# Routed experts: inner width split 112 and 64 instead of 88 and 88, with five down products per block

### Which function is being tuned?

```python
probs = jax.nn.softmax(x @ gate_w.T, axis=-1)
routing_weights, selected = jax.lax.top_k(probs, TOP_K)      # TOP_K = 2, then normalised
...
g = jnp.einsum('nh,eih->nei', x, expert_gate)
u = jnp.einsum('nh,eih->nei', x, expert_up)
y = jnp.einsum('nei,ehi->neh', jax.nn.silu(g) * u, expert_down)
out = out + jnp.einsum('neh,ne->nh', y, combine)
```

### Which lines change?

The inner width is cut at 112 instead of 88. Of the last 64 inner values, the high half stays in partitions 0 to 63 and the low half goes to partitions 64 to 127 of the same tile. The down weights of these 64 rows are loaded twice, into partitions 0 to 63 and 64 to 127. One product of 128 rows then gives high x high and low x high of this part together. VectorE's subtraction for the low half becomes two operations of 128 columns. TensorE waits for the low half ahead of the fourth product instead of the first. The loads of the down weights become three per expert instead of one.

```diff
-IH = I // 2
+IA = 112
+IB = I - IA
...
-            return w[0:IH, e * EX_W + GU_W + hl * 2 * D:e * EX_W + GU_W + (hl + 1) * 2 * D]
+            return w[:, e * EX_W + GU_W + hl * 2 * D:e * EX_W + GU_W + (hl + 1) * 2 * D]
...
-            loads.append(down_t[s:s + I, :].rearrange("(i p) o -> p i o", p=IH))
+            loads.append(down_t[s:s + I, :])
...
-            return 16 * (KD if is_gu(i) else 1)
+            return 16 * (KD if is_gu(i) else 3 if is_dn(i) else 1)
...
+                elif is_dn(i):
+                    sp.dma_start(to[:, 0:D], loads[i][0:P]).then_inc(l_pc[i], 16)
+                    for a in range(2):
+                        sp.dma_start(to[a * IB:(a + 1) * IB, D:2 * D], loads[i][IA:I]).then_inc(l_pc[i], 16)
...
-                    nc.scalar.copy(hT[0:IH, j % 2, 0], bank[0:IH, 4 + j % 2, 0:2 * P].rearrange("p (i n) -> p i n", i=2)
+                    nc.scalar.copy(hT[0:IA, j % 2, 0], bank[0:IA, 4 + j % 2, 0:2 * P].rearrange("p (i n) -> p i n", i=2)
                                    ).then_inc(x_hh, 1)
...
                 def h_low(j):
                     dve.wait_ge(x_hh, f * NBK + j + 1)
-                    nc.vector.tensor_tensor(hT[0:IH, j % 2, 1], bank[0:IH, 4 + j % 2, 0:2 * P].rearrange("p (i n) -> p i n", i=2),
-                                            hT[0:IH, j % 2, 0].bitcast(F32), ALU.subtract).then_inc(x_hl, 1)
+                    nc.vector.tensor_tensor(hT[0:IA, j % 2, 1, 0], bank[0:IA, 4 + j % 2, 0:P],
+                                            hT[0:IA, j % 2, 0, 0].bitcast(F32), ALU.subtract)
+                    nc.vector.tensor_tensor(hT[IB:P, j % 2, 0, 1], bank[0:IB, 4 + j % 2, P:2 * P],
+                                            hT[0:IB, j % 2, 0, 1].bitcast(F32), ALU.subtract).then_inc(x_hl, 1)
...
                     for i in range(2):
-                        ins = nc.tensor.matmul(bank[0:IH, 4 + j % 2, i * P:(i + 1) * P], hx[:, j % 2, i * IH:(i + 1) * IH],
-                                               ident, start=True, stop=True, is_transpose=True)
+                        n = (IA, IB)[i]
+                        ins = nc.tensor.matmul(bank[0:n, 4 + j % 2, i * P:(i + 1) * P], hx[:, j % 2, i * IA:i * IA + n], ident,
+                                               start=True, stop=True, is_transpose=True)
                     ins.then_inc(x_th, 1)
 
                 def down(j, w):
                     pe.wait_ge(x_hh, f * NBK + j + 1)
-                    pe.wait_ge(x_hl, f * NBK + j + 1)
                     if j >= 2:
                         pe.wait_ge(x_y, f * NBK + j - 1)
-                    for n, (i, (a, c)) in enumerate((i, ac) for i in range(2) for ac in PASSES):
-                        ins = nc.tensor.matmul(bank[:, 6 + j % 2, 0:D], hT[0:IH, j % 2, a, i, :],
-                                               w_ex[0:IH, bass.ds(w + GU_W + (c * 2 + i) * D, D)],
-                                               start=(n == 0), stop=(n == 5))
+                    for n, (k, a, i, c) in enumerate(((IA, 0, 0, 0), (IA, 0, 0, 1), (IB, 0, 1, 1), (IA, 1, 0, 0), (P, 0, 1, 0))):
+                        if n == 3:
+                            pe.wait_ge(x_hl, f * NBK + j + 1)
+                        ins = nc.tensor.matmul(bank[:, 6 + j % 2, 0:D], hT[0:k, j % 2, a, i, :],
+                                               w_ex[0:k, bass.ds(w + GU_W + (c * 2 + i) * D, D)],
+                                               start=(n == 0), stop=(n == 4))
                     ins.then_inc(x_dn, 1)
```

More of the change, by code:

```diff
@@ L332, in is_gu, with is_dn @@
             return FIRST_EX <= i < FIRST_B and (i - FIRST_EX) % 2 == 0
+        def is_dn(i):
+            return FIRST_EX <= i < FIRST_B and (i - FIRST_EX) % 2 == 1
         def loaded(i):
-            return 16 * (KD if is_gu(i) else 1)
+            return 16 * (KD if is_gu(i) else 3 if is_dn(i) else 1)
         ex = list(range(FIRST_EX, FIRST_B))
@@ L502, in load @@
                         sp.dma_start(to[:, k], loads[i][k * P:(k + 1) * P]).then_inc(l_pc[i], 16)
-                else:
-                    if FIRST_EX <= i < FIRST_B:
-                        to = to.rearrange("p (i n) -> p i n", i=2)
+                elif is_dn(i):
+                    sp.dma_start(to[:, 0:D], loads[i][0:P]).then_inc(l_pc[i], 16)
+                    for a in range(2):
+                        sp.dma_start(to[a * IB:(a + 1) * IB, D:2 * D], loads[i][IA:I]).then_inc(l_pc[i], 16)
+                else:
                     sp.dma_start(to, loads[i]).then_inc(l_pc[i], 16)
```

### What does the profiler show before the change?

How to read it: one execution, slowest core, us unless ns; L and a number is a source line. 1 busy time by engine, 2 the same in 40 slices (tenths; PEclk the granted TensorE clock), 3 DMA queues, 4 the chain that set the end, 5 groups by cost and what they waited for, 6 DMA issues and landing times.

```text
span 939.1 us, 16984 instructions
## 1 busy us (share of the span) xinstructions
PE 823.7 (88%) x5737; PEld 599.6 (64%) x5737; DVE 586.7 (62%) x1742; ACT 374.7 (40%) x852; POOL 303.0 (32%) x365
## 2 busy tenths in 40 slices
PE   6979979979968899998989998899899988799980
PEld 5858858758846688956445744574457445588970
DVE  5657757657655465635775677478647773655545
ACT  3315315315213355522463436344624452255540
POOL 2140543144153133420342334234513321334440
PEclk9999999999998999998799979999989799899995
DMA  9999202003101333332410441035103210333328
GB/s 273 284 284 266 71 1 85 8 2 97 52 1 46 119 114 113 109 102 48 118 38 1 119 151 46 2 115 169 33 1 113 68 46 1 113 109 114 114 80 274
DMA packets 61324, 91.59 MB, mean 98 GB/s; under 512 B 7992, under 2 KB 45880, under 8 KB 61240
## 3 DMA queue, kind: packets, MB, share of 16 engines
q1 hardware_dynamic: 54040, 71.23, 26.6%
q0 software_dynamic: 6816, 18.75, 6.2%
q10 hardware_dynamic: 384, 0.52, 0.2%
HBM read 36.60 MB, written 41.29 MB: 83 GB/s over the span
## 4 chain that ended last, share of the span: by engine, by line
PE 55%; DVE 15%; issue 10%; ACT 8%; POOL 7%; DMA 4%; SPq 0%; POOLq 0%; DVEq 0%; ACTq 0%
PE bank L1517 11%; PE bank L1935 4%; PE bank L1752 4%; PE bank L1703 4%; POOL ytd L663 4%; PE bank L1860 3%; PE bank L1537 3%; PE bank L1772 3%; PE bank L1565 3%; PE bank L1915 3%; PE bank L1602 3%; POOL sc L647 2%; PE bank L1820 2%; DVE st L979 2%; DMA big<-ks 1%
## 5 line engine op out<-in xcount | busy, mean ns | idle before, releaser
L663 POOL DMA_INDIRECT ytd<-ys,ydest x78 | 74.7, 958 | 135.7 <-ACT ys L866 132.6
L635 POOL DMA_INDIRECT xsd<-xf,sidx x64 | 64.7, 1011 | 114.7 <-DVE sidx L1098 77.4
L1537 PE MATMUL bank<-ident 128*128 128x512 bf16 x391 | 98.6, 394 | 0.0
L1752 PE MATMUL bank<-w_ex,xT 128*128 x468 | 95.8, 340 | 3.1 <-DVE xT L1320 0.8
L1752 PEld LDWEIGHTS bank<-w_ex,xT 128*128 128x128 f32 x468 | 74.0, 190 | 9.3 <-issue 8.1
L1772 PE MATMUL bank<-w_ex,hT 88*128 x468 | 75.7, 297 | 2.6 <-ACT hT L859 2.2
L1517 PE MATMUL bank<-xt,w_sg 128*128 128x512 f32 x288 | 73.7, 405 | 4.6 <-ACT xt L748 4.6
L647 POOL TENSOR_TENSOR sc<-ve,cst 128x16 f32<-128x16 f32 x16 | 46.4, 2902 | 94.9 <-DVE ve L1224 93.6
L1772 PEld LDWEIGHTS bank<-w_ex,hT 88*128 88x128 f32 x468 | 60.4, 189 | 11.1 <-issue 9.1
L1517 PEld LDWEIGHTS bank<-xt,w_sg 128*128 128x128 f32 x288 | 53.0, 191 | 19.9 <-ACT xt L748 5.6
L623 POOL TENSOR_TENSOR rstd<-vl,cst 128x2 f32<-128x2 f32 x32 | 24.3, 759 | 121.7 <-DVE vl L984 121.7
(11 more groups left out here) (219 smaller groups left out, 1837.6 us busy)
## 6 DMA issues: line engine op xcount, KB each, us to landing
xsd<-rowb SPq DMA_DIRECT2D x3, 5590.0 KB, 47.1
xg<-xsd SPq DMA_DIRECT2D x78, 130.0 KB, 2.2
yg<-ytd SPq DMA_DIRECT2D x8, 1024.0 KB, 6.2
big<-edge SPq DMA_DIRECT2D x32, 128.0 KB, 2.7
big<-xt SPq DMA_DIRECT2D x64, 64.0 KB, 2.1
big<-ks SPq DMA_DIRECT2D x56, 64.0 KB, 2.1
xd<-xb SPq DMA_DIRECT2D x6, 512.0 KB, 3.1
ex_raw<-in_gu_t SPq DMA_DIRECT2D x16, 176.0 KB, 7.0
```

Of the source, the lines that this page charges most:

```text
L635: pool.indirect_dma_start(xsd, bass.IndirectOffsetOnAxis(sidx[:, n % 2, j, t:t + 1], 0), xf[:, t, :], None).then_inc(l_sc, 16)
L663: pool.indirect_dma_start(ytd, bass.IndirectOffsetOnAxis(ydest[:, j:j + 1], 0), ys[:, j % NYS, :], None).then_inc(l_ys[j % NYS], 16)
L1537: nc.tensor.matmul(bank[:, o, :], ident16[:, :], ident16[:, None, :].broadcast_to([P, 4, P]), start=True, stop=True, skip_group_check=True)
L1752: ins = nc.tensor.matmul(bank[:, 2 + j % 2, 0:2 * I], xT[:, j % 2, a, k, :], w_ex[:, bass.ds(w + (c * KD + k) * 2 * I, 2 * I)], start=(n = ...
```

### What were the times without the change?

| | |
|---|---|
| median of 3 runs | 934.26 us (930.96 to 937.43) |
| the profiled execution | 940.8 us, its span 939.1 us |
| mean granted TensorE clock | 0.949 |
| TensorE busy over the span | 823.7 us (88%) |
| VectorE, ScalarE, GpSimd busy | 586.7, 374.7, 303.0 us |
| 860 to 880 us (second expert stage) | TensorE 19.80 of 20 us, weight loads 18.09, VectorE 11.73, ScalarE 10.50; granted clock 1.00 |
| 320 to 340 us (first expert stage) | TensorE 19.39 of 20 us, granted clock 1.00 |
| fill of the row store in DRAM (3 x 5.6 MB, behind the expert weights in the same queue) | GpSimd waits for it until 94.45 us, then issues scatters until 105.4 us; its next work comes at 113.76 us |

### What was expected?

The prediction took the 2.21 us ring through silu and h to limit the expert blocks; 0.18 us saved per four blocks gave 3.6 us in all, with side terms fitting in slack. It forecast 930.5 us, range 925 to 936.

### What happened to the run time?

Run time went up by 0.68%.

The changed kernel takes 940.28 us (median of 11 runs, 936.39 to 944.82), beside 934.96 us for the kernel before in the same rounds (930.11 to 944.95). The ratio is 1.0068, with a 95% interval of 1.0044 to 1.0092: slower by 0.7%, some 6.4 us. One product in six is gone, and TensorE's own busy time hardly moves: 823.7 us before, 822.4 after.

The account below looks back on a forecast made before the run.

Parts of the forecast that it names:

- priced a down product at 0.116 us: Expert stages, TensorE: one product costs the group's pitch, 0.116 us; over 78 blocks 9.0 us, the ceiling of the gain.
- The ring through silu and h: Expert blocks: turn, up products, silu, product h, turn take 2.21 us, which the change doesn't shorten.
- the blocks of 2.3 us: Expert stages: about two of four blocks sit near 2.3 us and can fall to the ring's 2.21.
- The saving of 0.18 us in four blocks: Expert stages: two of four blocks fall from near 2.3 to 2.21 us, together 0.18 us.
- the block with the register load: Expert stages: the one of four blocks that loads the weight registers has no slack.
- the 3.6 us: Both expert stages: 0.18 us saved per four blocks gives 3.6 us in all.
- The side terms: VectorE's two low-half operations, 0.55 us instead of 0.42, fit its idle time; start loads delay the row store's fill 2 us.
- The fill of the row store: Kernel start: a further 0.5 MB of loads delays it an estimated 2 us, under the 8 us GpSimd has there.
- The strongest way to a slower end: Expert blocks: longer VectorE work delays h by 0.1 us each, the ring grows to 2.3 us or more, about 942 us.

### Why was the prediction wrong?

**The main cause of the slowdown is the product of 64 rows among products of 112 and 128.** The prediction expected 930.5 us, a small gain, and the kernel took 940.28 us. It priced a down product at 0.116 us, the distance of the loads in the old group, and put the changes from 112 to 64 rows and back at nothing. This step failed. In the changed kernel the distance is 0.11 us between loads of 112 or 128 rows, but 0.33 us into the product of 64 rows and 0.31 us out of it, some 0.4 us more, against 0.116 us saved. The group lasts 0.99 us from its first load to the turn of h, where six products took 0.71 to 0.72. An ordinary block of the changed kernel (one of 128 rows of tokens, without the loading of registers, counted from one turn of h to the next) has no wait left: 0.21 us from the turn of h to up, 0.91 to the turn of the next rows, 0.27 to down and 0.99 to the next turn of h make 2.38 us. In the old kernel the same four make 0.21 + 0.91 + 0.27 + 0.72 = 2.11 us, and the rest up to its 2.20 to 2.31 us was waiting.

With this product taken at 128 rows (it then adds low x low too), and the wait for the low half set one product earlier for that, the ordinary blocks fell to 2.20 us and the time was that of the kernel before (ratio 1.0018, interval 0.9989 to 1.0046, where the change has 1.0068). The old kernel with one of its six products cut to 64 rows was 3.0% slower, and with all six cut only 1.5%: what costs is the switch between sizes, not the small product. The Trainium skill has the rule, in "TensorEngine Tiling (Array Packing)", section "Key Properties": a change of the tiling mode, and not just of the tile, drains TensorE. The trace agrees if a product of 64 rows counts as another mode, with the 0.33 and 0.31 us above; no row names the mode. Between 88 and 128 rows, and between 112 and 128, no price is seen (0.11 to 0.12 us).

The trace of the old kernel held this price already, and the prediction did not look there. In the attention, twelve loads of 32 rows (products of 256 columns) follow each other in pairs 0.12 us apart, at a granted clock of 1.00. The first load of 128 rows behind them starts 0.32 us after the last pair (44.41 to 44.73 us), and so it is, to 0.01 us, at all twelve such places. There the first load of 128 rows also has a semaphore to wait for, so this is a hint and no test:

```profile
43.82 0.77 PEld L1565 LDWEIGHTS bank<-big,ks 32*128 32x128 f32 x12 [0.20 <-DVE work L1208]
44.73 0.52 PEld L1595 LDWEIGHTS bank<-qk,kvm 128*128 128x128 f32 x4
```

**The ring through silu and h was right.** The prediction named a ring (turn, up, silu, product h, turn) of 2.21 us which a shorter down group can't shorten. With one product left out of the old kernel, and with the change at full rows, the ordinary blocks came down to 2.20 and 2.21 us, and the first load of the turn stood 0.05 us behind the end of h. That step held.

**That the blocks of 2.3 us were TensorE's own work, with the low half of h there half a block early, was wrong.** They waited for the low half. In the old kernel the low half ends at 873.04 and 875.35 us, and down starts at 873.24 and 875.54, 0.2 us later each time. A second ring runs through down, the copy out, the high half and the low half, and it is 2.30 us long. With all six products kept and only the wait moved behind the fourth, the ordinary blocks fell from 2.30 to 2.21 us. TensorE's engine row says 19.80 of 20 us busy in this stretch, and yet each such block held some 0.2 us in which it waited. The Trainium skill warns of this in "Trainium Kernel Development and Optimization", section "Performance Expectations", where it calls matmul busy time a bad metric for how close a kernel is to roofline, because matmuls are pipelined; the trace agrees with the 0.2 us.

This error hid that the change does two things to the second ring. It also waits for the low half only at the fourth product. That was worth far more than the product: with the wait put back to the front of the changed kernel it took 970.9 us instead of 940.3, with blocks of 2.80 us. Without this part the change would have cost 3.9%, not 0.7%.

**The saving of 0.18 us in four blocks was given back where registers are loaded.** The prediction left the block with the register load at its length, as it has no slack. With the loss removed, three blocks fell to 2.20, 2.21 and 2.20 us, but that block rose from 2.56 to 2.75 us, so that 38 blocks took 88.91 us instead of 89.00. The loading has a record of its own, on TensorE's sequencer. These are its durations (ns: shortest/median/longest) from 820 to 900 us, in the old kernel, in the changed one, in the changed one with full rows, and in the old one with the low products last:

```profile
L1785 PEldq TENSOR_LOAD <-ewt x8: 365/378/388, 829.2 to 894.9; - x8
...
L1796 PEldq TENSOR_LOAD <-ewt x8: 354/374/392, 824.5 to 893.1; - x8
...
L1796 PEldq TENSOR_LOAD <-ewt x9: 472/483/496, 824.5 to 899.6; - x9
...
L1786 PEldq TENSOR_LOAD <-ewt x9: 589/613/634, 823.4 to 899.8; - x9
```

In all four kernels it starts 0.05 us after the end of h, and up starts 0.26 us after the loading ends, with few exceptions. So the 0.19 us have two parts. The old turn, from which the block is counted, came 0.13 us after h, late by a busy TensorE, and at full rows it comes 0.05 us after it: 0.08 us that the late turn had hidden. The other 0.11 us are the loading itself, 0.48 us instead of 0.38. Why it takes longer there, and 0.61 us with the low products last, no run shows. No run took the loading away either, but in the old kernel with one product of 64 rows the turn came so late (0.52 us after h) that the loading lay behind it, and that block took 2.69 us like all others. That a saving in the ordinary blocks did not shorten the sum is shown by three runs (38 blocks in 88.91, 89.61 and 90.30 us). So the 3.6 us that the prediction counted on came to nothing even where no product of 64 rows stood in the way.

**The side terms held.** VectorE's two operations start 0.31 us apart and the second lasts 0.28 us, 0.59 us together where 0.55 was estimated; they delay nothing in the changed order. The fill of the row store now lets GpSimd go at 97.36 us instead of 94.45, 2.9 us later where 2 us was estimated, and GpSimd's next work begins at 113.55 us instead of 113.76. The strongest way to a slower end that the prediction named, VectorE's longer work, was not the cause; that its time of 942 us came near the measured one is luck.

### What carries over to other kernels?

Before a contraction is cut to save a product, look at the row sizes that then follow each other on TensorE: a lone product of 64 rows among products of 88, or of 112 and 128, cost 0.4 us, more than three products of 256 columns at 0.116 us. Where the data allows it, take the small one at full rows; here the stacked halves make the 128-row product a valid one. And where TensorE is "busy" for 99%, measure distances between loads, and follow each of its waits back by the end time of what it needs, before calling the stretch TensorE-bound: here two rings and a register load stood right behind it, and six products of 88 rows or five took the same time.

### What did the runs show of the hardware?

- The switch between row sizes cost 0.20 to 0.22 us each way at a granted clock of 1.00: 0.33 and 0.31 us in the changed kernel, 0.32 and 0.31 in the old kernel with one product of 64 rows, beside 0.11 without it. With all six products at 64 rows it was 0.20 us once on the way in (0.47 instead of 0.27 us behind the turn of the rows) and 0.2 us once on the way out.
- Six products of 64 rows had their loads within 0.77 us, as six of 88 rows did; the number of rows alone, 64 or 88, changed nothing.
- The turns of h in the changed kernel are recorded with 112 and then 64 columns (128*112, 128*64), 0.11 us apart, and here no price was seen: from the turn to the up products it was 0.21 us in ordinary blocks, as before with twice 88 columns. So in these traces it is the change of rows that costs; a change of columns between such transposes did not.
- Nearly all ordinary blocks of a kernel came out alike to 0.01 us where one ring or TensorE alone bound them (2.38, 2.69, 2.80); in the old kernel two rings of nearly the same length gave a mix of 2.20 and 2.30 us.
- The loading of four register values from a tile on TensorE's sequencer took 0.37 to 0.38 us in the old and the changed kernel, but 0.48 us with the change at full rows, 0.53 with one product left out and 0.61 with the low products last (medians in the second stage). The next product's load started 0.26 us after it, with few exceptions. The reason for the difference is open.
